# Softmax left undivided with its sums from a column of ones, and the second layer's router one iteration ahead

### Which function is being tuned?

```python
# block 1, on layernorm(h)
q, k, v = (x @ wq.T), (x @ wk.T), (x @ wv.T)          # 12 heads of 16
q, k = rope(q), rope(k)
attn = softmax(where(causal, q @ k.T / 4, -inf))
h = h + (attn @ v) @ wo.T
# block 2, on layernorm(h)
probs = softmax(x @ Wg.T + bg); top_w, top_idx = top_k(probs, 2)
combine = zeros(t, 8).at[top_idx].add(top_w)
hw = (x @ A + ba) * combine
qkv = x @ Wqkv.T + bqkv + 2 * (hw @ Bm + combine @ bb)
h = h + (softmax(q @ k.T / 4) @ v) @ Wproj.T + bproj
```

### Which lines change?

The exponentials are transposed and multiplied with the values undivided. The values are now kept as 17 columns for each head and image, the last a column that holds 1 in the rows of that image and 0 elsewhere, so the product gives each head's sum beside its 16 channels, with queries on the rows. `scale_outputs` takes the reciprocal of those sums and multiplies; `o_transpose` then turns the rows to channels for the projection. `divide` and the sums in `last_softmax` go. ScalarE copies the values once (`vraw`), and GpSimd writes the masked copies (`mask_values`). In layer 2 the transposes, low-rank product and router of unit `u + 1` are issued in iteration `u`, and the projection of `u - 3` instead of `u - 2`. Orders and waits on all engines follow. The diff, cut to its core:

```diff
@@ -130,16 +130,19 @@
         rs = win[:, 0, 2:4].rearrange("p a (g d) -> p (a g) d", d=HD)
         qr = sb("qr", [P, 2, 3 * DIM + 2 * HD])
-        vs = xsq[:].rearrange("p c n -> p (c n)")[:, 0:9 * 2 * (DIM + HD)].rearrange("p (b i c) -> p b i c", b=3, i=3)
+        vs = xsq[:].rearrange("p c n -> p (c n)")[:, 0:3 * HEADS * 3 * (HD + 1)].rearrange(
+            "p (b h i d) -> p b h i d", b=3, h=HEADS, i=3)
         qT = win[:, 1].rearrange("p k n -> p (k n)")[0:96, 0:4 * P].rearrange("p (u b t) -> p u b t", u=2, b=2)
         kT = win[:, 2].rearrange("p k n -> p (k n)")[0:96, 0:8 * P].rearrange("p (u b t) -> p u b t", u=2, b=4)
         pr = sb("pr", [P, 2, 6 * MOST])
+        vraw = sb("vraw", [P, 2, DIM])
         mx = sb("mx", [P, 6 * 3])
-        pT = sb("pT", [P, HEADS, SEQ])
-        rec = sb("rec", [P, 2, 6 * 3])
+        pT = sb("pT", [P, HEADS, SLOT])
+        rec = sb("rec", [P, 6 * 3])
+        rows_out = sb("rows_out", [P, 3, 6 * HD])
         oT = sb("oT", [P, 2, P])
         pso = ctx.enter_context(nc.psum_tensor("pso", [P, 3, 512], F32))
...
@@ -376,6 +378,19 @@
                 nc.gpsimd.tensor_tensor(hid[0:n, u % TILES, :], hid[0:n, u % TILES, :], lws[0:n, L_BP:L_BP + DIM],
                                         ALU.add).then_inc(bias_added, 1)
+            def mask_values(u):
+                n = rows_of(u)
+                pool.wait_ge(values_out, u + 1)
+                if u >= 3:
+                    pool.wait_ge(attended, u - 2)
+                for i in range(count(u)):
+                    v = nc.gpsimd.tensor_scalar(vs[0:n, u % 3, :, i, 0:HD],
+                                                vraw[0:n, u % 2].rearrange("p (h d) -> p h d", d=HD),
+                                                cn[0:n, C_IMG + i:C_IMG + i + 1], None, ALU.mult)
+                v.then_inc(values_masked, 1)
             def w2_rest(k):
                 pool.wait_ge(w2_high, k + 1)
@@ -383,10 +398,12 @@
             root(0)
             for u in range(UNITS):
-                if u + 1 < UNITS:
+                if u < TILES:
                     root(u + 1)
-                if u < TILES:
                     rotate(u)
+                if TILES <= u + 2 < UNITS and u + 1 >= TILES:
+                    root(u + 2)
+                mask_values(u)
                 if 2 <= u < 5:
                     w2_rest(u - 2)
...
@@ -496,17 +522,11 @@
             def v_evac(u):
                 n = rows_of(u)
-                act.wait_ge(values_zeroed, 1)
-                act.wait_ge(d_cn, 16)
                 act.wait_ge(values_ready, u + 1)
-                if u >= 3:
-                    act.wait_ge(attended, u - 2)
-                for i in range(count(u)):
-                    e = nc.scalar.activation(value_heads(u, i),
-                                             bank[7][0:n, 0:DIM].rearrange("p (s g d) -> p s g d", s=2, d=HD), ACT.Copy,
-                                             scale=cn[0:n, C_IMG + i:C_IMG + i + 1])
-                e.then_inc(values_out, 1)
+                if u >= 2:
+                    act.wait_ge(values_masked, u - 1)
+                nc.scalar.activation(vraw[0:n, u % 2], bank[7][0:n, 0:DIM], ACT.Copy).then_inc(values_out, 1)
             def qkt_evac(u):
                 n = rows_of(u)
...
+                if TILES < u + 1 < UNITS:
+                    xt_evac(u + 1)
                 if 0 <= a < UNITS:
                     qkt_evac(a)
                 if layer2:
-                    act.wait_ge(tokens_t_out, u + 1)
-                    nc.scalar.activation(xTh[:, 0, 0:rows_of(u)], xT[:, 0, 0:rows_of(u)], ACT.Copy).then_inc(tokens_high2, 1)
-                if layer1:
-                    if b >= 0:
-                        pt_evac(b)
-                    if a >= 0:
-                        exps(a)
-                    v_evac(u)
-                    if u == 1:
-                        embed_evac(1)
-                    if 2 <= u < 5:
-                        act.wait_ge(embed_summed, 2)
-                        nc.scalar.activation(w2h[:, u - 2], w_qkv2[:, u - 2], ACT.Copy).then_inc(w2_high, 1)
-                    if b >= 0:
-                        o_evac(b)
-                    continue
-                if b < LAST:
+                    hw_evac(u)
+                if u >= 3:
+                    o_evac(u - 3)
+                if TILES < u + 1 < UNITS:
+                    router_exp(u + 1)
+                if b == LAST:
+                    last_pt_evac()
+                elif b >= 0:
                     pt_evac(b)
-                else:
-                    last_pt_evac()
-                if layer2:
-                    router_exp(u)
-                    o_evac(b)
-                    hw_evac(u)
-                if a < LAST:
+                if TILES < u + 1 < UNITS:
+                    tokens_high(u + 1)
+                if a == LAST:
+                    last_exps()
+                elif 0 <= a < LAST:
                     exps(a)
-                elif a == LAST:
-                    last_exps()
                 if layer2:
                     qr_evac(u)
+                if u < UNITS:
                     v_evac(u)
-                else:
-                    o_evac(b)
+                if u + 1 == TILES:
+                    xt_evac(TILES)
+                    router_exp(TILES)
+                    tokens_high(TILES)
+                if u == 1:
+                    embed_evac(1)
+                if 2 <= u < 5:
+                    act.wait_ge(embed_summed, 2)
+                    nc.scalar.activation(w2h[:, u - 2], w_qkv2[:, u - 2], ACT.Copy).then_inc(w2_high, 1)
+            o_evac(LAST)
         @block.vector
...
@@ -802,19 +820,17 @@
                                         top.unsqueeze(3).to_broadcast([P, 3, 2 * c, SEQ]),
                                         ALU.subtract).then_inc(scores_shifted, 1)
-            def divide(u, between=None):
-                dve.wait_ge(exps_ready, u + 1)
-                e, g = probs(u), 6 * count(u)
-                m = mark(nc.vector.tensor_reduce(rec[:, 0, 0:g], e, AX_X, ALU.add))
-                if between is not None:
-                    between()
+            def scale_outputs(u):
+                dve.wait_ge(attended, u + 1)
+                if u >= 1:
+                    dve.wait_ge(outputs_t, u)
+                o, c = attended_rows(u), count(u)
+                over = rec[:, 0:6 * c].rearrange("p (g i) -> p g i", g=6)
+                m = mark(nc.vector.reciprocal(over, o[:, :, :, HD]))
                 after(m)
-                m = mark(nc.vector.reciprocal(rec[:, 1, 0:g], rec[:, 0, 0:g]))
-                after(m)
-                nc.vector.tensor_tensor(e, e, rec[:, 1, 0:g].unsqueeze(2).to_broadcast([P, g, SEQ]),
-                                        ALU.mult).then_inc(probs_ready, 1)
+                nc.vector.tensor_tensor(rows_out[:, 0:c].rearrange("p i (g d) -> p g i d", d=HD), o[:, :, :, 0:HD],
+                                        over.unsqueeze(3).to_broadcast([P, 6, c, HD]), ALU.mult).then_inc(outputs_scaled, 1)
             def last_softmax():
@@ -830,16 +846,6 @@
                     nc.vector.tensor_tensor(last_probs(r), scores_of[r],
                                             mx[:, parts[r]].unsqueeze(2).to_broadcast([P, n, SEQ]),
                                             ALU.subtract).then_inc(last_scores_shifted, 1)
-                for r in range(3):
-                    dve.wait_ge(last_exps_ready, r + 1)
-                    m = mark(nc.vector.tensor_reduce(rec[:, 0, parts[r]], last_probs(r), AX_X, ALU.add))
-                after(m)
-                m = mark(nc.vector.reciprocal(rec[:, 1, 0:3 * n], rec[:, 0, 0:3 * n]))
-                after(m)
-                for r in range(3):
-                    nc.vector.tensor_tensor(last_probs(r), last_probs(r),
-                                            rec[:, 1, parts[r]].unsqueeze(2).to_broadcast([P, n, SEQ]),
-                                            ALU.mult).then_inc(last_probs_ready, 1)
             def residual(u):
                 t, n = u % TILES, rows_of(u)
...
@@ -902,43 +910,45 @@
             x_rest(0)
             for u in range(UNITS + 2):
                 a, b = u - 1, u - 2
-                layer2 = TILES <= u < UNITS
                 if u < TILES:
-                    if u >= 3:
-                        residual(u - 3)
                     if u + 1 < TILES:
                         token(u + 1)
                     stats(u + 1)
                     if a >= 0:
                         softmax_shift(a)
+                    normalise(u + 1)
+                    if u >= 3:
+                        residual(u - 3)
                     rope(u)
-                    normalise(u + 1)
                     rotate_keys(u)
                     if u == 1:
                         embed_low(1)
-                    following = (lambda: x_rest(u + 1)) if u + 1 < TILES else None
-                    if a >= 0:
-                        divide(a, following)
```

(172 more changed lines are left out.)

28 lines of the change are left out of this document (11 added, 17 removed).

### What did one profiled run look like?

How to read it: one execution, slowest core, us unless ns; L and a number is a source line. 1 busy time by engine, 2 the same in 40 slices (tenths; PEclk the granted TensorE clock), 3 DMA queues, 4 the chain that set the end, 5 groups by cost and what they waited for, 6 DMA issues and landing times.

```text
span 150.0 us, 5013 instructions
## 1 busy us (share of the span) xinstructions
PE 129.8 (87%) x2042; PEld 107.4 (72%) x2042; DVE 112.6 (75%) x335; ACT 75.6 (50%) x208; POOL 32.5 (22%) x51
## 2 busy tenths in 40 slices
PE   6996999999999979696978788978799898969990
PEld 2476989857998968584856667767678787758780
DVE  2379999931458399989898999696787889688530
ACT  3899996301101243736445544646457483744620
POOL 6004700008314040334334331111011111000000
PEclk9999999999999999999999999999999999999999
DMA  5999960000000000000000000000000000000000
GB/s 139 352 399 414 440 281 5 4 0 0 7 0 2 0 4 0 0 4 4 0 0 4 7 0 4 0 4 0 7 2 20 0 25 4 16 11 8 23 23 15
DMA packets 2936, 8.36 MB, mean 56 GB/s; under 512 B 529, under 2 KB 1122, under 8 KB 2786
## 3 DMA queue, kind: packets, MB, share of 16 engines
q1 hardware_dynamic: 2770, 7.66, 13.2%
q10 hardware_dynamic: 144, 0.39, 1.0%
HBM read 7.59 MB, written 0.45 MB: 54 GB/s over the span
## 4 chain that ended last, share of the span: by engine, by line
PE 43%; DVE 29%; ACT 15%; issue 7%; DMA 2%; ACTq 0%; DVEq 0%
PE pso L998 9%; PE ppt L998 6%; ACT xsq L506 5%; PE bank L1322 4%; DVE pr L816 3%; PE bank L1165 3%; DVE mx L799 3%; PE bank L1065 2%; DMA gb<-in_tokgb 2%; DVE pr L801 2%; PE bank L1161 2%; PE bank L1160 2%; ACT win L519 2%; PE bank L977 1%; DVE bns L733 1%
## 5 line engine op out<-in xcount | busy, mean ns | idle before, releaser
L355 POOL TENSOR_TENSOR mv<-mv,cn 111x1 f32<-111x1 f32 (+1 forms) x12 | 6.6, 549 | 39.2 <-DVE mv L737 39.2
L998 PE MATMUL pso<-xh,ws 128*128 128x240 f32 (+1 forms) x72 | 13.8, 298 | 1.2 <-DVE ws L649 1.2
L525 ACT ACTIVATE pr<-pr 128x666 f32<-128x666 f32 (+1 forms) x11 | 7.8, 711 | 12.8 <-DVE pr L801 12.7
L506 ACT ACTIVATE xsq<-pso,cn 111x192 f32<-111x192 f32 (+1 forms) x32 | 11.3, 417 | 5.8 <-PE pso L1124 3.0
L998 PE MATMUL ppt<-xh,ws 128*128 128x240 f32 (+1 forms) x72 | 13.3, 291 | 0.0
L998 PEld LDWEIGHTS pso<-xh,ws 128*128 128x128 f32 x72 | 10.5, 191 | 3.6 <-issue 3.4
L532 ACT ACTIVATE pT<-ppt 111x444 f32<-111x444 f32 (+1 forms) x11 | 6.0, 541 | 12.9 <-PE ppt L1272 12.9
L1283 PE MATMUL ppt<-pT,xsq 111*32 111x37 f32 (+1 forms) x768 | 11.2, 199 | 0.4 <-ACT pT L532 0.2
L1283 PEld LDWEIGHTS ppt<-pT,xsq 111*32 111x32 f32 (+1 forms) x768 | 9.8, 110 | 2.2 <-ACT pT L532 1.4
L1272 PE MATMUL ppt<-cn,pr 128*111 128x128 f32 (+1 forms) x66 | 10.8, 284 | 0.7 <-DVE pr L816 0.6
L998 PEld LDWEIGHTS ppt<-xh,ws 128*128 128x128 f32 x72 | 10.5, 189 | 0.0
(11 more groups left out here) (201 smaller groups left out, 356.5 us busy)
## 6 DMA issues: line engine op xcount, KB each, us to landing
lws<-in_lw SPq DMA_DIRECT2D x1, 2124.0 KB, 15.4
xin<-in_x SPq DMA_DIRECT2D x6, 336.0 KB, 6.6
win<-in_tokw SPq DMA_DIRECT2D x3, 576.0 KB, 8.2
win<-in_tokw SPq DMA_DIRECT2D x2, 384.0 KB, 8.3
win<-in_tokw ACTq DMA_DIRECT2D x1, 384.0 KB, 3.5
cn<-in_con SPq DMA_DIRECT2D x1, 363.5 KB, 8.6
out<-hid SPq DMA_DIRECT2D x4, 83.2 KB
out<-hid SPq DMA_DIRECT2D x2, 55.5 KB
```

Of the source, the lines that this page charges most:

```text
L355: nc.gpsimd.tensor_tensor(mv[0:n, u % 2, 3:4], mv[0:n, u % 2, 2:3], cn[0:n, C_HALF:C_HALF + 1], ALU.pow).then_inc(token_rstd, 1)
L506: e = nc.scalar.activation(value_heads(u, i), bank[7][0:n, 0:DIM].rearrange("p (s g d) -> p s g d", s=2, d=HD), ACT.Copy, scale=cn[0:n, C_ ...
L525: nc.scalar.activation(p, p, ACT.Exp, scale=SMAX_SCALE).then_inc(exps_ready, 1)
L998: mm = pe.matmul(patches(bank[2 * ih + b0], a), weights(c, k, part), moving(v[:, c], a, half, ih), start=opens, stop=closes, skip_group_ch ...
```

### How long did it take before?

| | kernel before |
|---|---|
| median of 3 | 152.24 us (151.72 to 152.33) |
| the profiled execution's own time | 151.78 us |
| its span in the profile | 150.0 us |
| TensorE (PE) busy | 129.8 us, 87% |
| TensorE weight load (PEld) busy | 107.4 us, 72% |
| VectorE (DVE) busy | 112.6 us, 75% |
| ScalarE (ACT) busy | 75.6 us, 50% |
| GpSimd (POOL) busy | 32.5 us, 22% |
| chain that ended last, by engine | PE 43%, DVE 29%, ACT 15%, issue 7%, DMA 2% |

### Faster or slower?

Change in run time: +3.4%.

| | before | after |
|---|---|---|
| median | 152.03 us (151.72 to 152.33, 4 runs) | 157.37 us (156.66 to 157.72, 4 runs) |
| ratio after to before | | 1.034, 95% interval 1.029 to 1.039 |
| the profiled execution's own time, its span | 151.78 us, 150.0 us | 157.58 us, 155.8 us |
| PE busy | 129.8 us | 135.7 us |
| DVE busy | 112.6 us | 100.0 us |

A median is over all timed launches; a ratio leaves out launches over 1.5% above the fastest of the same kernel, which had a lower granted clock.

What follows compares the result with a forecast made beforehand. From about 62 us to the end VectorE and TensorE share the limit. Layer 1's 3.5 us and layer 2's 4 us, with nothing from the last unit, make 7.5 us off 152.24: 145.0 us predicted, range 141.0 to 150.0.

Steps and rivals of the forecast that it cites:

- in layer 2 the router leaves the loop: Layer 2: TensorE's 0.7 us wait for scaled states and 0.3 us of its work go; 0.8 us in each of five, 4 us.
- Layer 1, 0.7 us for each of five iterations: Layer 1: VectorE's relief lies on the path, partly kept by TensorE and a new wait; 3.5 us in all.
- The last unit loses a sum and a division but gains a scaling: nothing: Tail: the saved sum and division against a scaling, transposes and their evacuation behind the attention; no gain counted.
- TensorE's work, 0.3 us less an iteration: Attention on TensorE: 12 products of 51 columns for 36 of 37, plus up to six small transposes; 0.3 us less.
- The way to the other side: VectorE and TensorE alternate: 0.5 us more in ten iterations, 1 us in the tail, 158 us; slower by over 0.5%: 0.09.
- The value copies on GpSimd: Value copies leave ScalarE for GpSimd; neither engine is near its limit, and no gain was counted.

### Why was the prediction wrong?

The forecast was 145.0 us, from gains that add up to 7.5 us (152.24 less 7.5 is 144.7); the change took 157.37 us against 152.03, a loss of 5.3 (ratio 1.034, 1.029 to 1.039).

**The main cause: the start of the router's lead, at the seam of the layers.** A router one iteration ahead needs one extra at the start. VectorE runs it in the last iteration of layer 1 and then unit 7's normalisation, and TensorE's program asks for unit 7 before anything else. TensorE stood idle for 4.7 us (86.2 to 90.8 us), and its granted clock was at 0.50 for the 8.6 us behind. The stretch from the score maximum of unit 4 to that of unit 5 (the seam) took 16.0 us for 9.2, and the next one 10.3 for 7.8, together 9.3 us. With the router put back into its experts' iteration (and TensorE's order in layer 2 changed with it) the seam took 9.17 us at the full clock, with the undivided softmax, the scaling and GpSimd's copies in place. With the idle time filled by 55 products that nothing reads the kernel took 153.84 us, so about 3.5 us of the loss are the clock's. With unit 5's work put ahead of unit 7's and 25 such products it took 152.54 us, level with the kernel before.

**The step that failed: "in layer 2 the router leaves the loop", 0.8 us for each of five iterations.** TensorE's wait for the scaled router states, 3.5 us in five iterations, is gone, as forecast. The sum is near as well, 35.6 us for 40.5 from unit 6 to unit 11, but not evenly: three full iterations gave 0.6 us each, and 2.4 us came in the one step, from unit 9 to unit 10, in which the lead is used up and VectorE has no router left. The prediction priced the steady state and put the iteration in which the lead is built at nothing. Even with the clock held and unit 5's work first the seam took 13.9 us for 9.2, 4.7 us, which is nearly all that layer 2 gave: VectorE was busy for 11.3 of the 13.9 us, with two routers in them, and for 8.8 of the 9.2 before, with one. With the router put back the kernel took 153.14 us in its one launch at the full clock, so in that order the undivided softmax brought no gain over the kernel before either: it kept the gain in layer 1 (21.2 us for 23.4), but the tail took 9.45 us for 6.45.

**Layer 1, 0.7 us for each of five iterations: right for three.** From unit 1 to unit 4 they took 21.25 us for 23.39, 0.7 each. The one ahead of them gained 0.3 us (6.49 for 6.81), and the fifth was the seam.

**"The last unit loses a sum and a division but gains a scaling: nothing": wrong by 3.2 us.** From the last score maximum to the end of the last residual it took 9.69 us for 6.45. The unit before it now has its outputs transposed, copied and projected ahead of the last unit's probabilities. With that order turned and 25 of the 27 filling products taken out the stretch took 8.65 us, so the order and those products carry 1.0 us of the 3.2 and the rest stays open: the longer chain and what the lower clock took in that run are in it, and how it divides was not tried.

**TensorE's work, 0.3 us less an iteration: too much.** Attention took 0.9 us a unit for 1.0, although its columns went from 1,332 to 612, and the transposes added 0.3 us; a full iteration of layer 2 has TensorE busy for 7.66 us where it was 7.75. The columns did not set the pace: the same 24 instructions took 0.91 us with 51 columns and 0.90 with 34 (7.3 us in eight units, 3.6 in four). Their weight loads took 0.78 us of the 0.91; that these set it is likely but not tested.

**The way to the other side that the prediction named was not the one, though its 158 us lies close to the 157.4 measured.** It had VectorE and TensorE wait for each other in every iteration, at 0.5 us each, and 1 us more in the tail. That the number comes out is chance: every regular iteration of both layers was faster than before, by 0.3 us or more, and the loss came from the start of the lead.

The value copies on GpSimd helped, and the prediction had given them nothing: with them back on ScalarE the kernel took 160.07 us, 2.7 us more, though ScalarE was busy for 49% of the span only. From unit 6 to unit 11 TensorE then waited 2.7 us for ScalarE, for 0.3.

### What carries over to other kernels?

Price the first and the last iteration of a software pipeline by themselves, from the program order of every engine: what is the first thing that the busiest engine asks for there, and how much work does its supplier put ahead of it? Work that is ready must stand ahead of work that must still be made. When TensorE is idle for a few microseconds, count the slow stretch behind it too, and look at the granted clock of each stretch before a change of order is judged: the same order at the seam took 159.6 us without and 152.5 us with 25 idle-filling products.

### What did the runs show of the hardware?

- With unit 5's work put ahead of unit 7's at the seam the granted clock fell to 0.50 where TensorE had no single idle time over 1.41 us. It had been busy for 1.76 of 3.50 us (85.0 to 88.5 us) and then for 1.79 of 1.80. It was at the lower clock from 90.3 to 106.9 us, and busy for all of the last 11.4 us of that. In the changed kernel the idle time was 4.7 us, and 8.6 us of dense work at the lower clock followed. So a shorter gap was followed by a longer slow stretch. The Trainium skill, in "TensorE: Matmul & The Clock Gate", section "The HAM clock gate", has the array's clock halved by a gate that looks at how busy the engine has lately been; by that rule, the trace agrees, since the seam was at 1.00 in both kernels whose idle time there was filled with products.
- At the lower clock a projection of four instructions took 1.56 us, and 0.87 us at the full one.
- The 24 instructions of a unit's attention took 0.91 us with 51 moving columns each and 0.90 with 34, so between these two numbers the columns did not count (the rows were 111 and 74). Their weight loads took 0.78 us.
- VectorE's product of the router's states took 0.74 us in three traces (the changed kernel at 89.73 us, the one with 55 filling products, the one with the other tail). In each GpSimd began a bias addition within 0.01 us of it. In the four traces in which GpSimd ran nothing beside it, the same product took 0.29 us; with the value copies back on ScalarE that was at 89.73 us too. The Trainium skill, in "GPSIMD Engine Reference", section "Specifications", has GpSimd share its SBUF interfaces with VectorE, with contention where VectorE's instruction has two SBUF inputs. This product has two, and the traces agree.
